# State-space chunks: the skip and carried rows added by VectorE in place of a product with the identity, and the gated rows turned between the taps and z

## The chip, the cores and the metric

The kernel runs on one core of one Trainium2 chip. The metric is the time of one launch on the device in microseconds (us), lower is better. Names: TensorE is PE (its weight loads are PEld), VectorE is DVE, ScalarE is ACT, GpSimd is POOL, SyncE is SP. PSUM is the memory into which TensorE writes, in eight banks (`PS[:, bank, ...]`); SBUF is the rest of the memory on the chip.

## What is computed

The reference is one block on x of shape (8, 1024, 128) in float32: attention, a layer of experts, a state-space layer (of the Mamba-2 form), and the layer of experts again, each added to x. The change lies in the state-space layer only. Cut to it:

```python
zxbcdt = einsum('bld,ed->ble', x, W_in)            # z, xBC, dt
dt = softplus(dt + dt_bias)
xBC = silu(conv4(xBC) + conv_b)                    # xs, B, C
def step(h, inp):                                  # over the 1024 rows
    h = h * exp(dt*A) + (dt * x_t) * B_t
    return h, einsum('bhpn,bn->bhp', h, C_t)
y = ys + D * xs                                    # the skip
y = y * silu(z)                                    # the gate
y = y * rsqrt(mean(y*y) + EPS) * norm_w
return einsum('ble,de->bld', y, W_out)
```

## The kernel before

The layer is done batch by batch (B = 8), and each batch in T = 8 chunks of P = 128 rows; n = 8b + t counts the chunks. Inside a chunk the scan becomes products of matrices, so `ys` has two parts: one from rows of the same chunk (`intra`) and one from the state carried into it (`inter`). There are H = 4 heads of 64 columns, DI = 256 together.

Each engine runs a hand-written list in order (`sequence` on each), and semaphores (`m_...`) join them; `wait_ge` waits for a count, and `reached` is the same, left out where the count is not positive. Within one iteration t, TensorE does for chunk t and its neighbours, in this order:

- `inter`: C times the carried state, into bank 6 (L1229, waits `m_h`)
- `turn` of chunk t-1: transposes its gated rows `yb` into bank 7 (L1260, L1261, waits `m_y4`)
- in some iterations work for the next batch: `m_rows_t2` (L917) at t = 0, `m_steps` (L924) at t = 1, `m_sums` (L932, needs `av` from VectorE's L1387) at t = 4
- `rows_in` of chunk t+1: four taps of the convolution folded into the projection of x (L1210, four matmuls) and z (L1212), into bank 2
- `leave` of chunk t-1: the output product (L1265, L1266, waits `m_ytc`)
- `m_project` (L950) at t = 0, 1, 4, 5: the channels B or C of half a batch, into bank 0 or 7. For the second channel group it waits until VectorE has taken all taps of the first from that bank (`m_cn`)
- `state`: what the chunk adds to the carried state (L1254)
- `intra`: first the identity times `xD` (L1240), then for each head its own rows (L1244), all accumulated in bank 5
- `front` of chunk t+1: C times B into bank 4 (L1221), B transposed (L1223).

GpSimd's `scaled_rows` writes `xdt` (L491), `xD` = D * xs (L493) and `xw` (L498). Its `joined` adds the rows from the carried state, `y1`, to `xD` for t > 0 (L505, signals `m_yx`). So `xD` holds skip and carried rows when the identity product takes it into PSUM.

VectorE's list in an iteration: `from_state` (L1847, `y1` from bank 6), `mixed` (L1840, writes `MT`, signals `m_mt`), `mean_square` (L1867) of chunk t-1, pieces of the softplus of the next batch at t = 1, 2, 3, taps of B and C (`m_tap`, L1399 and L1402) in six of the eight iterations, statistics of a later batch, `next_state` (L1856, signals `m_h`), `leave` (L1873, adds the output to X), `gated` (L1863, bank 5 times `zs` into `yb`, signals `m_y4`), the first tap (k, w = 0) of a projection at t = 0, 1, 4, 5, and `decay_scan` (L1833) for the next chunk.

ScalarE's list: `square` (L853) and `turned` (L847, copies the turned rows to SBUF, signals `m_ytc`) of chunk t-1, work for the next batch (at t = 1 `m_softplus_exp` with a table load, at t = 4 `m_decays`, L570 and L573, with table loads on both sides), `gates` of chunk t+1 (L835, L837: silu of the rows and of z), `m_last_tap` (L590, and its tail L593, signal `m_t3`) at t = 0, 1, 4, 5, and `channels` (L843).

Of the kernel before, what the change touches and what calls it, by code (L numbers as in the profile page):

```python
# [13 lines left out]
def hybrid_block_kernel(nc: bass.Bass, Q: bass.AP, rot_w: bass.AP, scale: bass.AP, bias: bass.AP,  # L14
# [11 lines left out]
    ALU = mybir.AluOpType  # L26
# [5 lines left out]
    T = S // P  # L32
# [6 lines left out]
    H = D_skip.shape[0]  # L39
    DI = W_out.shape[1]  # L40
# [10 lines left out]
    with ctx:  # L51
# [72 lines left out]
        def part(which, shape):  # L124
# [103 lines left out]
            a_pv a_oc a_ss a_nc a_cl a_pw a_fc a_x  # L228
            m_bn m_ag m_ve m_rs m_nm m_xn m_tr m_xf m_dp m_sp m_ex1 m_dt m_cs m_dec m_ea m_dq m_dc m_dw
            m_db0 m_db1 m_px m_t3 m_cn m_cv m_xz m_xs m_zs m_G m_bt m_xb m_L m_mt m_xdt m_xw m_xD m_hc m_in m_y1 m_yx m_ie  # L230
            m_st m_h m_y4 m_sq m_ms m_rr m_yt m_ytc m_o m_x m_pad o_done""".split()
        names += """f_bn f_ag f_ve f_rs f_nm f_xn f_tr f_xh f_xf f_xl f_gl f_lg f_th f_cw f_ct f_ctc
            f_h f_s f_g f_w f_hi f_lo f_o f_yc f_yb f_x f_wr f_c3""".split()
        for k in (0, 1):
# [8 lines left out]
        def reached(eng, sm, value):  # L243

            if not (isinstance(value, int) and value <= 0):
                eng.wait_ge(sm, value)
# [14 lines left out]
        def follow(b, t, par):  # L261

            return (b, t + 1, par) if t + 1 < T else (b + 1, 0, 1 - par)
# [91 lines left out]
        def _(pool):  # L355
# [127 lines left out]
            def scaled_rows(b, t, par):  # L483

                n = b * T + t
                x4 = xb[:, t % 2, 0:DI].rearrange("p (h e) -> p h e", h=H)
                pool.wait_ge(s["m_xs"], n + 1)
                reached(pool, s["m_ie"], n - 1)
                if t == 0:
                    pool.wait_ge(s["m_dec"], b + 1)  # L490
                pool.tensor_tensor(xdt[:, t % 2], x4, dtv[:, par, t, :].unsqueeze(2).broadcast_to([P, H, HD]),  # L491
                                   ALU.mult).then_inc(s["m_xdt"], 1)
                pool.tensor_tensor(xD[:, t % 2].rearrange("p (h e) -> p h e", h=H), x4,  # L493
                                   bc[:, R_D:R_D + H].unsqueeze(2).broadcast_to([P, H, HD]), ALU.mult).then_inc(s["m_xD"], 1)
                if t < T - 1:
                    pool.wait_ge(s["m_xdt"], n + 1)
                    reached(pool, s["m_st"], b * (T - 1) + t - 1)
                    pool.tensor_tensor(xw[:, t % 2], xdt[:, t % 2], dec[:, par, 1, t, :].unsqueeze(2).broadcast_to([P, H, HD]),  # L498
                                       ALU.mult).then_inc(s["m_xw"], 1)
# [409 lines left out]
        def _(pe):  # L909
# [289 lines left out]

            experts(0)  # L1200

            def rows_in(b, t, par):

                n = b * T + t
                reached(pe, s["m_zs"], n)
                if t % HT == 0:
                    pe.wait_ge(s["m_xf"], b * 2 + t // HT + 1)
                for w in range(TAPS):
                    c = slice(PADW - PAD + w + t * P, PADW - PAD + w + (t + 1) * P)
                    pe.matmul(PS[:, 2, 0:DI], xT2[:, par, c], wt[:, w, :], start=(w == 0), stop=(w == PAD))  # L1210
                c = slice(PADW + t * P, PADW + (t + 1) * P)
                pe.matmul(PS[:, 2, DI:2 * DI], xT2[:, par, c], wz[:], start=True, stop=True).then_inc(s["m_xz"], 1)  # L1212

# [18 lines left out]
            def intra(b, t):  # L1232

                n = b * T + t
                if t > 0:
                    pe.wait_ge(s["m_yx"], b * (T - 1) + t)
                else:
                    pe.wait_ge(s["m_xD"], n + 1)
                reached(pe, s["m_y4"], n)
                pe.matmul(PS[:, 5, 0:DI], ident, xD[:, t % 2, :], start=True, stop=False)  # L1240
                pe.wait_ge(s["m_mt"], n + 1)
                pe.wait_ge(s["m_xdt"], n + 1)
                for h in range(H):
                    m = pe.matmul(PS[:, 5, h * HD:(h + 1) * HD], MT[:, h, :], xdt[:, t % 2, h, :], start=False, stop=(h == H - 1))  # L1244
                m.then_inc(s["m_ie"], 1)

            def state(b, t):
                n = b * T + t
                pe.wait_ge(s["m_xw"], b * (T - 1) + t + 1)
                pe.wait_ge(s["m_xb"], n + 1)  # L1250
                reached(pe, s["m_h"], b * (T - 1) + t)
                if t > 0:
                    pe.wait_ge(s["m_y1"], b * (T - 1) + t)
                pe.matmul(PS[:, 6, DI:2 * DI], xb[:, t % 2, DI:DI + P], xw[:, t % 2].rearrange("p h e -> p (h e)"),  # L1254
                          start=True, stop=True).then_inc(s["m_st"], 1)

            def turn(n, t):
                pe.wait_ge(s["m_y4"], n + 1)
                reached(pe, s["m_x"], n)
                pe.transpose(PS[:, 7, 0:P], yb[:, t % 2, 0:P], ident)  # L1260
                pe.transpose(PS[:, 7, P:2 * P], yb[:, t % 2, P:2 * P], ident).then_inc(s["m_yt"], 1)  # L1261

            def leave(n):
                pe.wait_ge(s["m_ytc"], n + 1)
                pe.matmul(PS[:, 7, 2 * P:2 * P + D], yT[:, 0, :], woT[:, 0, :], start=True, stop=False)  # L1265
                pe.matmul(PS[:, 7, 2 * P:2 * P + D], yT[:, 1, :], woT[:, 1, :], start=False, stop=True).then_inc(s["m_o"], 1)  # L1266

            def sequence(b, par, first):
                last = isinstance(b, int) and b == B - 1
                for t in range(T):  # L1270
                    hf, c = divmod(t, HT)
                    n = b * T + t
                    nb, nh = (b, 1) if hf == 0 else (b + 1, 0)
                    more = not (last and hf == 1)
                    if t > 0:
                        inter(b, t)
                    if not (first and t == 0):
                        turn(n - 1, (t - 1) % T)
                    if not last:
                        if t == 0:  # L1280
                            m_rows_t2(b + 1, 0)
                        if t == 1:
                            m_steps(b + 1, 1 - par)
                        if t == 4:
                            m_sums(b + 1, 1 - par)
                    if not (last and t == T - 1):
                        rows_in(*follow(b, t, par))
                    if not (first and t == 0):
                        leave(n - 1)
                    if more and c < 2:  # L1290
                        m_project(nb, nh, c, par if hf == 0 else 1 - par)
                    if last and t == 2:
                        e_rows_t(NG, 1)
                    if last and t == 3:
                        pe.wait_ge(s["f_xh"], NG + 1)
                        e_gate(NG, PS[:, 1])
                    if last and t == T - 1:
                        e_gate_t(NG, 0, 0)
                    if t < T - 1:
                        state(b, t)  # L1300
                    intra(b, t)
                    if not last:
                        if t == 0:
                            m_rows_t2(b + 1, 1)
                        if t == 4:
                            m_decay_t(b + 1)
                    if not (last and t == T - 1):
                        front(*follow(b, t, par)[:2])
                if last:
                    pe.wait_ge(s["f_ctc"], 2 * NG + 2)  # L1310
                    e_hidden(NG, -3, 0)
                    turn(b * T + T - 1, T - 1)
                    leave(b * T + T - 1)
# [12 lines left out]
        def _(dve):  # L1326
# [523 lines left out]
            def next_state(b, t):  # L1850
# [3 lines left out]
                else:  # L1854
                    dve.wait_ge(s["m_hc"], b * (T - 2) + t)
                    dve.tensor_tensor(hst[:, (t + 1) % 2], heads(PS[:, 6, DI:2 * DI]), hc[:], ALU.add).then_inc(s["m_h"], 1)  # L1856

            def gated(n, t):
                dve.wait_ge(s["m_ie"], n + 1)
                dve.wait_ge(s["m_zs"], n + 1)  # L1860
                reached(dve, s["m_yt"], n - 1)
                reached(dve, s["m_sq"], n - 1)
                dve.tensor_tensor(yb[:, t % 2, :], PS[:, 5, 0:DI], zs[:, t % 2, :], ALU.mult).then_inc(s["m_y4"], 1)  # L1863
# [5 lines left out]
            def leave(n, t):  # L1869
                dve.wait_ge(s["m_rr"], n + 1)  # L1870
                dve.wait_ge(s["m_o"], n + 1)
                xt = X[:, n, :]
                dve.scalar_tensor_tensor(xt, PS[:, 7, 2 * P:2 * P + D], yrs[:, t:t + 1], xt, ALU.mult,  # L1873
                                         ALU.add).then_inc(s["m_x"], 1)

            def sequence(b, par, first, turn_no):
                last = isinstance(b, int) and b == B - 1
                for t in range(T):
# [25 lines left out]
                        next_state(b, t)  # L1904
                    if not (first and t == 0):
                        leave(n - 1, (t - 1) % T)
                    gated(n, t)
                    if t in (1, 2, 3) and not last:
                        m_softplus(b + 1, 1 - par, (2, 9, 15)[t - 1], (6, 12, 17)[t - 1])
# [65 lines left out]
```

## Time and profile before

| | us |
|---|---|
| median of 3 runs | 1480.62 (1477.02 to 1482.43) |
| the profiled execution | 1479.16 |
| its span | 1477.3 |
| TensorE busy in the span | 1400.9 (95%) |
| VectorE busy | 1131.6 (77%) |
| ScalarE busy | 906.4 (61%) |
| GpSimd busy | 755.1 (51%) |

The span runs from the first to the last instruction of the profiled execution, and what the run's own time has beside it lies before and behind. Busy shares are means over attention, two layers of experts and the state-space stage, which has different limits from the others. A matmul in float32 is issued twice; the rows count both (x2 for one of them, x8 for four). In the rows a start to the next start on the same engine tells what an instruction costs in a row of them, since they overlap; the duration alone is longer.

### The profile page before, as it was taken

Reading aid. Unit: us, or ns where it says so; the run is one execution under the profiler, and the core shown is the slowest. Engines: PE = TensorE matmul, PEld = TensorE weight load, DVE = VectorE, ACT = ScalarE, POOL = GpSimd, SP = SyncE. Lnnn points to the kernel's source line nnn. Section 1 sums busy time; section 2 is a strip of 40 time slices with the busy share of each in tenths; the row PEclk is TensorE's granted clock in tenths of the full one; section 3 lists DMA queues with packets and bytes.
Section 4 is the critical chain, followed back from the end, with each engine's and each line's share of the span. In section 5 each row is a group of like instructions: output and inputs, shape, how many; then the busy total and the mean of one; then the engine's idle time right before and its main releaser. Section 6 shows DMA issues by size and latency. Waiting matters only on the chain. (4 is left out here: it accounts for less than half of the span.)

```text
span 1477.3 us, 28293 instructions
## 1 busy us (share of the span) xinstructions
PE 1400.9 (95%) x7836; PEld 1180.1 (80%) x7836; DVE 1131.6 (77%) x3201; ACT 906.4 (61%) x1773; POOL 755.1 (51%) x802
## 2 busy tenths in 40 slices
PE   4999999998999999998999999999988999999998
PEld 3888888886888888775888788788776888888886
DVE  5676777767888888886877877876766888888885
ACT  3555555565777777776555556455434777777775
POOL 1230000015667767764545545555555776776675
PEclk9999999999999999999999999999999999999999
DMA  6000000003223322322011101101101332333232
GB/s 170 15 1 0 0 0 0 0 1 115 96 78 114 115 73 98 115 71 102 1 58 59 56 4 58 57 1 59 58 1 58 123 130 80 113 129 117 83 122 79
DMA packets 42268, 96.49 MB, mean 65 GB/s; under 512 B 4499, under 2 KB 24394, under 8 KB 41162
## 3 DMA queue, kind: packets, MB, share of 16 engines
q1 hardware_dynamic: 37964, 92.95, 18.0%
q10 hardware_dynamic: 4222, 2.60, 0.6%
q8 instruction: 34, 0.56, 0.2%
q14 instruction: 48, 0.39, 0.1%
HBM read 90.68 MB, written 4.85 MB: 65 GB/s over the span
## 5 line engine op out<-in xcount | busy, mean ns | idle before, releaser
L384 POOL TENSOR_TENSOR kl<-AF,kh 128x512 fp32r<-128x512 f32 x288 | 371.7, 1292 | 214.3 <-ACT kh L674 212.9
L1521 DVE SCALAR_TENSOR_TENSOR PS<-PS,b1n,AF 128x512 f32<-128x512 f32 x256 | 193.5, 756 | 84.2 <-ACT AF L665 81.2
L665 ACT ACTIVATE AF<-PS,b1n 128x512 f32<-128x512 f32 x288 | 198.3, 689 | 76.2 <-PE PS L290 75.4
L288 PE MATMUL PS<-AR,w1h 128*128 128x512 f32 x576 | 231.0, 401 | 6.6 <-DVE AF L1536 5.4
L290 PE MATMUL PS<-AR,w1l 128*128 128x512 f32 x576 | 227.5, 395 | 0.0
L289 PE MATMUL PS<-AR,w1h 128*128 128x512 f32 x576 | 227.0, 394 | 0.0
L674 ACT ACTIVATE kh<-AF 128x512 fp32r<-128x512 f32 x288 | 181.7, 631 | 61.0 <-PE PS L290 42.6
L1536 DVE TENSOR_TENSOR AF<-PS,AF 128x512 f32<-128x512 f32 x256 | 176.8, 691 | 10.9
L288 PEld LDWEIGHTS PS<-AR,w1h 128*128 128x128 f32 x576 | 108.4, 188 | 41.8 <-DVE AF L1536 16.1
L290 PEld LDWEIGHTS PS<-AR,w1l 128*128 128x128 f32 x576 | 108.3, 188 | 25.6
L288 PE MATMUL PS<-kh,w2h 128*128 128x512 f32 x288 | 122.6, 426 | 5.0 <-POOL kl L384 4.8
L289 PEld LDWEIGHTS PS<-AR,w1h 128*128 128x128 f32 x576 | 108.6, 188 | 23.5
L1120 PEld LDWEIGHTS PS<-AF 128*128 128x128 f32 x1024 | 122.9, 192 | 3.9
L1120 PE MATMUL PS<-AF 128*128 128x128 f32 x1024 | 124.7, 275 | 0.0
L1210 PE MATMUL PS<-wt,AF 128*128 128x256 f32 x512 | 122.3, 382 | 0.0
L764 ACT ACTIVATE AF<-PS,nbias 128x1024 f32<-128x1024 f32 x64 | 71.4, 1115 | 81.9 <-DVE nbias L1703 81.6
L1699 DVE TENSOR_REDUCE nmx<-PS 128x1 f32<-128x1024 f32 x64 | 78.3, 1224 | 50.5 <-PE PS L290 49.6
L290 PE MATMUL PS<-kh,w2l 128*128 128x512 f32 x288 | 113.4, 394 | 0.0
L289 PE MATMUL PS<-kl,w2h 128*128 128x512 f32 x288 | 113.3, 393 | 0.0
L505 POOL TENSOR_TENSOR xD<-y,xD 128x256 f32<-128x256 f32 x56 | 40.7, 727 | 121.3 <-DVE y L1847 121.3
L1210 PEld LDWEIGHTS PS<-wt,AF 128*128 128x128 f32 x512 | 92.4, 190 | 10.0
L428 POOL TENSOR_TENSOR nrm<-nrm,half 128x4 f32<-128x4 f32 x16 | 16.1, 1007 | 151.7 <-DVE nrm L1726 151.7
(273 smaller groups left out, 3158.6 us busy)
## 6 DMA issues: line engine op xcount, KB each, us to landing
AF<-cw_rows SPq DMA_DIRECT2D x128, 512.0 KB, 5.4
AF<-decay_rows SPq DMA_DIRECT2D x8, 2048.0 KB, 7.2
X<-in_L_attn_a_Q_dram SPq DMA_DIRECT2D x8, 512.0 KB, 4.1
out_dram<-X SPq DMA_DIRECT2D x16, 256.0 KB, 2.3
AF<-in_L_ffn_rw_dram ACTq DMA_DIRECT2D x1, 1024.0 KB
AF<-in_L_ffn_rw_dram ACTq DMA_DIRECT2D x1, 512.0 KB
cw_rows<-cwT SPq DMA_DIRECT2D x32, 16.0 KB
AF<-in_L_attn_b_W_in_dram ACTq DMA_DIRECT2D x1, 384.0 KB
```

The lines of the kernel that those rows point to most:

```text
L288: pe.matmul(dst, ah, bh, start=start, stop=False)
L289: pe.matmul(dst, ah, bl, start=False, stop=False)
L290: return pe.matmul(dst, al, bh, start=False, stop=stop)
L384: pool.tensor_tensor(gl[:, o, :], gw[:, p % 3, :], fp(gh[:, o, :]), ALU.subtract).then_inc(s["f_lo"], 1)
L665: act.activation(sil[:, o, :], PS[:, 2 * o, :], ACT.Silu, bias=b1[:, ORD[p], 0:1]).then_inc(s["f_s"], 1)
L674: act.activation(gh[:, o, :], gw[:, p % 3, :], ACT.Copy).then_inc(s["f_hi"], 1)
L764: act.activation(Pr[:, t % 2, :], PS[:, 2 * (t % 2):2 * (t % 2) + 2, :], ACT.Exp, bias=nbias[:, t:t + 1], accum_out=lsum[:, t:t + 1]).then ...
L1120: m = pe.matmul(PS[:, 6 + t % 2, 0:D], PT[:, t % 2, k * P:(k + 1) * P], vf[:, k, :], start=(k == 0), stop=(k == T - 1))
L1210: pe.matmul(PS[:, 2, 0:DI], xT2[:, par, c], wt[:, w, :], start=(w == 0), stop=(w == PAD))
L1521: m = dve.scalar_tensor_tensor(gw[:, 0, :] if p == 0 else h, h, b1[:, ORD[p], 1:2], sil[:, o, :], ALU.add, ALU.mult)
L1536: dve.tensor_tensor(gw[:, p % 3, :], PS[:, 2 * o + 1, :], cwB[:, par, e, :], ALU.mult).then_inc(s["f_w"], 1)
L1699: dve.tensor_reduce(nmx[:, t:t + 1], PS[:, 2 * (t % 2):2 * (t % 2) + 2, :], AX.XY, ALU.max, negate=True).then_inc(s["a_nm"], 1)
```

## The change

- `intra` on TensorE has no product with the identity. Each head's matmul starts and stops its own accumulation in bank 5.
- VectorE has a new function `skipped` ahead of `gated`: it waits for the head products and for `m_yx` (at t = 0 `m_xD`), adds `xD` to bank 5 in place and signals `m_ys`, for which `gated` waits.
- On TensorE, `turn` of chunk t-1 stands in `rows_in` between the four taps and z; `leave` of chunk t-1 stands behind `state`.
- GpSimd waits for `m_y4` of an earlier chunk before it writes `xD`, since VectorE now reads it.

```diff
@@ scaled_rows (gpsimd)
                                    ALU.mult).then_inc(s["m_xdt"], 1)
+                reached(pool, s["m_y4"], n - 1)
                 pool.tensor_tensor(xD[:, t % 2].rearrange("p (h e) -> p h e", h=H), x4,
@@ rows_in (tensor)
-            def rows_in(b, t, par):
+            def rows_in(b, t, par, between=None):
...
                     pe.matmul(PS[:, 2, 0:DI], xT2[:, par, c], wt[:, w, :], start=(w == 0), stop=(w == PAD))
+                if between is not None:
+                    turn(*between)
                 c = slice(PADW + t * P, PADW + (t + 1) * P)
@@ intra (tensor)
                 n = b * T + t
-                if t > 0:
-                    pe.wait_ge(s["m_yx"], b * (T - 1) + t)
-                else:
-                    pe.wait_ge(s["m_xD"], n + 1)
                 reached(pe, s["m_y4"], n)
-                pe.matmul(PS[:, 5, 0:DI], ident, xD[:, t % 2, :], start=True, stop=False)
                 pe.wait_ge(s["m_mt"], n + 1)
                 pe.wait_ge(s["m_xdt"], n + 1)
                 for h in range(H):
-                    m = pe.matmul(PS[:, 5, h * HD:(h + 1) * HD], MT[:, h, :], xdt[:, t % 2, h, :], start=False, stop=(h == H - 1))
+                    m = pe.matmul(PS[:, 5, h * HD:(h + 1) * HD], MT[:, h, :], xdt[:, t % 2, h, :], start=True, stop=True)
                 m.then_inc(s["m_ie"], 1)
@@ sequence (tensor)
-                    if not (first and t == 0):
-                        turn(n - 1, (t - 1) % T)
+                    turned = None if first and t == 0 else (n - 1, (t - 1) % T)
...
                     if not (last and t == T - 1):
-                        rows_in(*follow(b, t, par))
-                    if not (first and t == 0):
-                        leave(n - 1)
+                        rows_in(*follow(b, t, par), turned)
+                    else:
+                        turn(*turned)
...
                     if t < T - 1:
                         state(b, t)
+                    if turned is not None:
+                        leave(n - 1)
                     intra(b, t)
@@ vector
+            def skipped(b, t):
+                n = b * T + t
+                dve.wait_ge(s["m_ie"], n + 1)
+                if t > 0:
+                    dve.wait_ge(s["m_yx"], b * (T - 1) + t)
+                else:
+                    dve.wait_ge(s["m_xD"], n + 1)
+                dve.tensor_tensor(PS[:, 5, 0:DI], PS[:, 5, 0:DI], xD[:, t % 2, :], ALU.add).then_inc(s["m_ys"], 1)
+
             def gated(n, t):
-                dve.wait_ge(s["m_ie"], n + 1)
+                dve.wait_ge(s["m_ys"], n + 1)
...
+                    skipped(b, t)
                     gated(n, t)
```

How it moves instructions is seen in one iteration t = 5. TensorE before, from `inter` to the head products:

```order
L1229 MATMUL PS<-AF 128x256 [waits m_h]
L1260 MATMUL PS<-mk,yb 128x128 [waits m_x,m_y4]
L1261 MATMUL PS<-mk,yb 128x128
L1210 MATMUL PS<-wt,AF 128x256 [waits m_zs]
L1210 MATMUL PS<-wt,AF 128x256 x3
L1212 MATMUL PS<-wz,AF 128x256
L1265 MATMUL PS<-woT,yT 128x128 [waits m_ytc]
L1266 MATMUL PS<-woT,yT 128x128
L950 MATMUL PS<-AF,wx 128x512 [waits m_t3,m_cn]
L1254 MATMUL PS<-xw,AF 128x256 [waits m_h,m_y1,m_xb,m_xw]
L1240 MATMUL PS<-xD,mk 128x256 [waits m_y4,m_yx]
L1244 MATMUL PS<-AF 128x64 [waits m_xdt,m_mt]
```

And now (a line of the changed kernel lies one to three off, so L1232 is `inter`, L1211 the taps, L1215 z, L951 the projection, L1252 `state`, L1242 the head products):

```order
L1232 MATMUL PS<-AF 128x256 [waits m_h]
L1211 MATMUL PS<-wt,AF 128x256 [waits m_zs]
L1211 MATMUL PS<-wt,AF 128x256 x3
L1258 MATMUL PS<-mk,yb 128x128 [waits m_x,m_y4]
L1259 MATMUL PS<-mk,yb 128x128
L1215 MATMUL PS<-wz,AF 128x256
L951 MATMUL PS<-AF,wx 128x512 [waits m_t3,m_cn]
L1252 MATMUL PS<-xw,AF 128x256 [waits m_h,m_y1,m_xb,m_xw]
L1263 MATMUL PS<-woT,yT 128x128 [waits m_ytc]
L1264 MATMUL PS<-woT,yT 128x128
L1242 MATMUL PS<-AF 128x64 [waits m_xdt,m_mt,m_y4]
L1242 MATMUL PS<-AF 128x64 x3
```

The two transpositions have moved behind the taps and the output product behind `state`, and L1240 is gone; the wait for `m_y4` of bank 5 stands at the head products.

VectorE before, from `next_state` of chunk 4 to `mixed` of chunk 5:

```order
L1856 TENSOR_TENSOR AF<-PS,hc 128x256 [waits m_hc,m_st]
L1873 SCALAR_TENSOR_TENSOR X<-PS,yrs,X 128x128 [waits m_o,m_rr]
L1863 TENSOR_TENSOR yb<-PS,AF 128x256 [waits m_yt,m_sq,m_zs,m_ie]
L1399 SCALAR_TENSOR_TENSOR AF<-PS,cw,AF 128x509 [waits m_cn,m_t3]
L1833 SCALAR_TENSOR_TENSOR AF<-AF,eye 128x512 [waits m_mt]
L1847 TENSOR_TENSOR y<-PS,dec 128x256 [waits m_yx,m_in]
L1840 TENSOR_TENSOR AF<-AF,PS 128x512 [waits m_ie,m_L,m_G]
```

And now:

```order
L1855 TENSOR_TENSOR AF<-PS,hc 128x256 [waits m_hc,m_st]
L1881 SCALAR_TENSOR_TENSOR X<-PS,yrs,X 128x128 [waits m_o,m_rr]
L1864 TENSOR_TENSOR PS<-PS,xD 128x256 [waits m_yx,m_ie]
L1871 TENSOR_TENSOR yb<-PS,AF 128x256 [waits m_yt,m_sq,m_zs,m_ys]
L1398 SCALAR_TENSOR_TENSOR AF<-PS,cw,AF 128x509 [waits m_cn,m_t3]
L1832 SCALAR_TENSOR_TENSOR AF<-AF,eye 128x512 [waits m_mt]
L1846 TENSOR_TENSOR y<-PS,dec 128x256 [waits m_yx,m_in]
L1839 TENSOR_TENSOR AF<-AF,PS 128x512 [waits m_ie,m_L,m_G]
```

The addition L1864 stands ahead of the gated product (L1871), which waits for it; the first tap, which waits for ScalarE's `m_t3`, and the scan stand behind both.

## Rows read from the trace of the kernel before

**Rows 1.** Table of stretches, the state-space stage; columns: stretch, length, each engine's busy time (instructions), granted clock, DMA share, GB/s.
```profile
706.00:1124.00 418.00, 393.40 (x2327) 337.30 (x2326) 317.31 (x853) 214.56 (x579) 226.04 (x362) 0.99 0.09 36
```

**Rows 2.** Order of time, VectorE, one batch (start us, us, row, [idle before]).
```profile
865.25 0.42 DVE L1863 TENSOR_TENSOR yb<-PS,AF 128x256 f32<-128x256 f32 x1 [0.58 <-PE PS L1244]
...
873.63 0.42 DVE L1863 TENSOR_TENSOR yb<-PS,AF 128x256 f32<-128x256 f32 x1 [0.50 <-PE PS L1244]
...
881.26 0.41 DVE L1863 TENSOR_TENSOR yb<-PS,AF 128x256 f32<-128x256 f32 x1
...
886.59 0.41 DVE L1863 TENSOR_TENSOR yb<-PS,AF 128x256 f32<-128x256 f32 x1
...
906.76 0.41 DVE L1863 TENSOR_TENSOR yb<-PS,AF 128x256 f32<-128x256 f32 x1
...
918.21 0.42 DVE L1863 TENSOR_TENSOR yb<-PS,AF 128x256 f32<-128x256 f32 x1 [0.58 <-PE PS L1244]
```

**Rows 3.** Order of time, from the gated product of chunk 4 to that of chunk 5.
```profile
893.52 0.42 DVE L1863 TENSOR_TENSOR yb<-PS,AF 128x256 f32<-128x256 f32 x1 [0.50 <-PE PS L1244]
...
893.86 0.73 DVE L1399 SCALAR_TENSOR_TENSOR AF<-PS,cw,AF 128x509 f32<-128x509 f32 x1
...
896.68 1.52 DVE L1399 SCALAR_TENSOR_TENSOR AF<-PS,cw,AF 128x510 f32<-128x510 f32 x2
...
898.33 1.12 PE L950 MATMUL PS<-AF,wx 128*128 128x512 f32 x2 [1.14 <-DVE AF L1399]
...
901.18 0.42 DVE L1863 TENSOR_TENSOR yb<-PS,AF 128x256 f32<-128x256 f32 x1 [0.59 <-PE PS L1244]
```

**Rows 4.** Order of time, TensorE, chunk 3.
```profile
881.14 0.70 PE L1229 MATMUL PS<-AF 128*128 128x256 f32 x2 [1.05 <-DVE AF L1856]
...
881.90 0.27 PE L1261 MATMUL PS<-mk,yb 128*128 128x128 f32 x1
882.01 1.89 PE L1210 MATMUL PS<-wt,AF 128*128 128x256 f32 x8
883.74 0.59 PE L1212 MATMUL PS<-wz,AF 128*128 128x256 f32 x2
884.17 0.38 PE L1265 MATMUL PS<-woT,yT 128*128 128x128 f32 x2
...
885.05 0.59 PE L1240 MATMUL PS<-xD,mk 128*128 128x256 f32 x2
885.48 1.00 PE L1244 MATMUL PS<-AF 128*128 128x64 f32 x8
```

**Rows 5.** Order of time, TensorE, the turn of chunk 7's rows.
```profile
912.14 0.33 PE L1260 MATMUL PS<-mk,yb 128*128 128x128 f32 x1 [0.21 <-DVE yb L1863]
```

**Rows 6.** Order of time, chunk 1, the last tap piece and the projection.
```profile
870.39 0.21 DVE L1402 SCALAR_TENSOR_TENSOR AF<-tail,cw,AF 128x1 f32<-128x1 f32 x1
...
870.87 0.59 PE L950 MATMUL PS<-AF,wx 128*128 128x512 f32 x1
```

**Rows 7.** Order of time, chunk 4, VectorE's L1387 and ScalarE.
```profile
887.14 0.19 DVE L1387 TENSOR_TENSOR av<-dtv,negA 128x32 f32<-128x32 f32 x1
...
887.55 0.39 ACT L847 ACTIVATE yT<-PS 128x256 f32<-128x256 f32 x1
...
891.96 0.69 ACT L590 ACTIVATE AF<-PS,cw 128x512 f32<-128x512 f32 x1 [0.37 <-PE PS L950]
...
892.54 0.17 ACT L593 ACTIVATE tail<-PS 128x3 f32<-128x3 f32 x1
```

**Rows 8.** Order of time, TensorE, its two longest waits around the stage.
```profile
680.00 0.63 PE L932 MATMUL PS<-av,mk 128*128 128x32 f32 x4 [2.29 <-DVE av L1387]
...
1083.15 1.22 PE L950 MATMUL PS<-AF,wx 128*128 128x512 f32 x1 [3.46 <-DVE AF L1402]
```

**Rows 9.** Groups by line, VectorE, the last batch from 1090 to 1124.
```profile
L1863 DVE TENSOR_TENSOR yb<-PS,AF 128x256 f32<-128x256 f32 x5 | 2.1, 425 | 3.3 <-PE PS L1244 3.3
```

**Rows 10.** Table of stretches, behind the wait at 1083.15.
```profile
1083.00:1086.00 3.00, 2.85 (x5) 1.64 (x6) 0.09 (x1) 0.69 (x1) 1.22 (x3) 0.50 0.00 0
```

More of the change, by code:

```diff
@@ L230, in hybrid_block_kernel @@
             m_db0 m_db1 m_px m_t3 m_cn m_cv m_xz m_xs m_zs m_G m_bt m_xb m_L m_mt m_xdt m_xw m_xD m_hc m_in m_y1 m_yx m_ie
-            m_st m_h m_y4 m_sq m_ms m_rr m_yt m_ytc m_o m_x m_pad o_done""".split()
+            m_st m_h m_ys m_y4 m_sq m_ms m_rr m_yt m_ytc m_o m_x m_pad o_done""".split()
         names += """f_bn f_ag f_ve f_rs f_nm f_xn f_tr f_xh f_xf f_xl f_gl f_lg f_th f_cw f_ct f_ctc
```

## The prediction

> **What bounds the kernel now.** I read the table of stretches first, and then the order of time of VectorE, TensorE and ScalarE. The table says: the state-space stage takes 418 us, TensorE is busy in 393.40 of them and VectorE in 317.31 [rows 1]. That looks like a TensorE stage, and an average can hide that single chunks have other limits. So the next view is the order of VectorE's gated products (L1863), one for each chunk of 128 rows, over one batch from 865.25 to 918.21 [rows 2]. I call the time from one gated product to the next a chunk's length. The reader is to look at the bracket at a row's end. Where it names TensorE (L1244), VectorE stood idle 0.50 to 0.59 us for the four head products, and TensorE set the pace. Where there is none, VectorE came late itself. The lengths are: chunk 1 8.38 us, chunk 2 7.63, chunk 3 5.33, chunk 4 6.93, chunk 5 7.66 [rows 2, 3], chunk 6 5.58, and chunks 7 and 0 together 11.45; the sum is 52.96, and every batch but the last repeats the pattern. The products that end chunks 2, 3 and 6 have no bracket: there VectorE has no slack at all. TensorE even waits for it, 1.05 us before the carried-state product L1229 [rows 4] and 1.14 us before the projection L950 in chunk 5, for the taps on VectorE [rows 3]. So about half of the chunks already hang on VectorE or on a loop through it.
>
> **What each edit costs.**
>
> *The product with the identity goes.* In TensorE's order it takes from 885.05 to 885.48, so 0.43 us of TensorE; the head products behind it take their 1.0 us as before [rows 4]. Sixty-four chunks make 27.5 us of TensorE, and this is the whole possible gain. Its wait for the joined rows (`m_yx`) goes to VectorE. The head products still need `m_mt`, which comes from L1840, right behind L1847 that feeds the join; so where TensorE waited for the join it now waits nearly as long for `m_mt`.
>
> *VectorE gets an addition of 128x256 with one operand and the result in PSUM.* No row has just this form. The nearest is the gated product itself, also 128x256 from PSUM and SBUF: 0.42 us [rows 2]. An instruction that does not need the one before it starts early: the tap at 893.86 begins 0.34 us after the 0.42 us product. One that waits for the one before it does not: two dependent taps of some 0.74 us take 1.52 together [rows 3]. The gated product now waits for the addition (`m_ys`), so I take 0.44 us for it; the bounds are 0.34 and 0.5. The Trainium skill (VectorE: DVE Perf Modes, "The DRAIN you can't avoid") says that a semaphore between two VectorE instructions costs nothing extra; by that the addition would cost 0.34, and the sum below would be some 3 us smaller. The dependent taps here speak for the longer value.
>
> *The transpositions (turn) move behind four taps, the output product (leave) behind the state product.* At best this removes the wait for the gated rows, 0.21 us in its row at 912.14, a little more counted from the transposition before it [rows 5]. But ScalarE copies the turned rows first in each chunk and does all its other work behind that copy. The copy now starts some 2 us later in a chunk.
>
> *GpSimd's new wait* (`m_y4` of the chunk before the last) is covered: it asks for a gated product that TensorE already had to see before the rows which GpSimd scales existed. I cost it at nothing; uncovered, it would hold GpSimd's L493, with VectorE's addition behind it.
>
> **Chunk by chunk**, one steady batch:
> - Chunk 1. The projection started at 870.87; the last piece of its taps on VectorE ended at 870.60 [rows 6], and in chunk 5 the projection followed its tap (896.68 + 1.52) by 0.13 [rows 3]. So it could have started at 870.73, and VectorE had 0.14 us to spare. The addition takes 0.44: +0.30. Leave, now behind the projection, takes the place of the identity product.
> - Chunks 2, 3 and 6. VectorE has no gap: +0.44 each, 1.32 together. What TensorE saves turns into waiting.
> - Chunk 4. TensorE first forms the sums of the decays (L932), which need `av` (L1387) from VectorE, 0.55 us after the gated product [rows 7]; this is 0.44 later, and the turn (two transpositions, each 0.11 to the next start [rows 4]) no longer fills that wait but follows it, while 0.43 of identity goes: +0.20.
> - Chunk 5. Here a new wait appears. In chunk 4 ScalarE copied the turned rows at 887.55, then did two table loads and the decays, the gates of the next chunk, and only then the last tap and its tail, until 892.71, of which 0.37 was a wait for the projection [rows 7]. That is 4.8 us of work behind the copy. VectorE's first tap needed this result only at 893.86 [rows 3]: 1.15 to spare. In the changed kernel the copy starts behind the `av` wait (ended 0.74+0.44 = 1.18 after the start of the addition), 0.7 of sums (four of the six matmuls L932 take 0.63 [rows 8]), 1.8 of taps (1.73 for their matmuls [rows 4]) and the transpositions: 4.15 us after it, against 0.96 before. So the tail is ready at 8.95, the chunk (7.13) is over, and the tap starts 1.8 us into the next one in place of 0.34: +1.46. All behind it slides: scan, L1840, two taps, the projection.
> - Chunks 7 and 0. TensorE sets the pace with room on VectorE: minus 0.44 for the identity and 0.1 for the gated rows, plus 0.2 because leave now follows the turn closely and waits for the copy: -0.35. Chunk 0: -0.44 and the wait for the gated rows [rows 5], some 0.4 with what lies before the idle stretch: -0.8.
>
> Chunks 1 to 7 add 0.30+1.32+0.20+1.46-0.35 = 2.93 us, in batches 0 to 6: +20.5. Chunk 0 of batches 1 to 7: -5.6. In chunk 0 of the first batch -0.4. The last batch has less on VectorE, and its gated products wait for TensorE (3.3 us in five) [rows 9]: six chunks gain 0.43, and chunk 1, where the projection waits 3.46 for VectorE [rows 8], loses 0.44: -2.2. The sum is **+12.3 us**. The profiled execution took 1479.16 us (span 1477.3), which makes 1491.5; it lies 1.5 below the median of the runs, 1480.62, so I forecast **1492 us**.
>
> **The rivals.**
>
> *The clock falls each batch* (slower still). In chunk 5 the taps wait for the late gates until 1.1 us after the start of the addition; with 1.73 for the taps, 0.22 and 0.43 for turn and z [rows 4] TensorE is done at 3.5, and the projection starts at 4.81+1.46 = 6.27: an idle time of some 2.8 us. The trace has 2.29 us idle before L932 with no drop, and 3.46 us idle before L950 of the last batch [rows 8]. Behind the longer one the granted clock is 0.50 [rows 10], the level of 1.2 GHz and not 2.4, and the first half of L950 has 1.22 us against 0.59 [rows 6]. 2.8 lies between. A drop costs the part from the projection to the gated product, 2.85 us at full clock [rows 3], nearly again; some 2.5 us. Four drops make 1502, seven 1509. The Trainium skill (TensorE: Matmul & The Clock Gate, "HAM oscillation — how this bites in real kernels") describes a kernel in which such waits throttle TensorE in every repetition; by that rule all seven batches pay, 1509.
>
> *ScalarE is not late* (no change that can be measured). If the tail in chunk 4 is ready in time, chunk 5 costs 0.44 in place of 1.46, 7.1 us less; with 0.34 for the addition, another 3. That gives 1481 to 1485. For it speaks that 1.15 us of slack exists; against it that ScalarE's order is fixed and the copy moves by 3.2.
>
> *TensorE was the bound after all* (faster). The mechanism: VectorE's additions fall into its 0.5 us waits for the head products and its waits for the state product, which now comes 0.44 earlier, and in chunks 2, 3 and 6 the late point is TensorE's wait and not VectorE's. Then every chunk where TensorE sets the pace keeps its 0.43: with half of them, 1479.2 - 14 = 1465; with all 64, 1452. It decides where VectorE has over 0.44 us idle per chunk that is not spent in waiting for what it itself delays. The missing brackets in rows 2 speak against it.
>
> *The change does not do what it says*: the order of instructions on the engines shows the identity gone on TensorE and the addition on VectorE, so this gets no chance.
>
> **Numbers.** 0.5%, or 7.4 us, is about what a measurement of this kernel tells from no change. Forecast 0.41 (1484 to 1497), clock 0.23, ScalarE in time 0.22, faster 0.14. The forecast's low edge and the third case lie within 0.5%, so faster 0.13, same 0.24, slower 0.63. The range 1474 to 1508 takes in the third case and six drops of the clock, and leaves out most of the faster one. The slower cases' own range is 1485 to 1508.
>
> **What would show it.** Right: the lengths of chunks 2, 3 and 6 near 8.07, 5.77 and 6.0, of chunk 5 near 9.1 with the first tap of VectorE waiting for ScalarE's L593 (now a line lower), and of chunks 7 and 0 together near 10.3; L950's wait in chunk 5 near 2.8 us. Wrong: gated products all waiting for TensorE, or no wait of a tap for ScalarE. If chunks 2 and 3 get shorter, the faster rival is true. A granted clock below 1.00 in batches 0 to 6 is the clock rival.

## The result, and the profile after

The changed kernel takes 1508.68 us (median; 1503.34 to 1511.51), the kernel before 1481.43 us beside it. The ratio is 1.0181, with a 95% interval of 1.0160 to 1.0202: slower by more than the 0.5% that the prediction took as measurable, and 0.7 us beyond the upper end of the range. The profiled execution took 1506.14 us, its span is 1504.3, 27.0 more than before.

The table of stretches (columns as in [rows 1]), the stage in the changed kernel:

```profile
709.00:1151.00 442.00, 384.66 (x2198) 318.08 (x2198) 348.62 (x915) 211.94 (x579) 231.90 (x361) 0.97 0.09 34
```

TensorE is busy 9 us less than in [rows 1] and VectorE 31 us more, and the stage is 24 us longer. The granted clock is 0.97 on the mean.

The order of time of VectorE in batch 4, which had the full clock throughout (the lines that end the chunks, with one gated product, L1871). The addition is L1864; it starts where the gated product started before, so from one to the next is a chunk's length as in [rows 2, 3]:

```profile
937.59 0.43 DVE L1864 TENSOR_TENSOR PS<-PS,xD 128x256 f32<-128x256 f32 x1 [0.30 <-PE PS L1242]
...
946.39 0.43 DVE L1864 TENSOR_TENSOR PS<-PS,xD 128x256 f32<-128x256 f32 x1 [0.31 <-PE PS L1242]
...
946.86 0.43 DVE L1871 TENSOR_TENSOR yb<-PS,AF 128x256 f32<-128x256 f32 x1
...
954.98 0.42 DVE L1864 TENSOR_TENSOR PS<-PS,xD 128x256 f32<-128x256 f32 x1
...
960.34 0.42 DVE L1864 TENSOR_TENSOR PS<-PS,xD 128x256 f32<-128x256 f32 x1
...
967.52 0.43 DVE L1864 TENSOR_TENSOR PS<-PS,xD 128x256 f32<-128x256 f32 x1 [0.29 <-PE PS L1242]
...
976.62 0.43 DVE L1864 TENSOR_TENSOR PS<-PS,xD 128x256 f32<-128x256 f32 x1 [0.30 <-PE PS L1242]
...
982.68 0.41 DVE L1864 TENSOR_TENSOR PS<-PS,xD 128x256 f32<-128x256 f32 x1
...
987.25 0.43 DVE L1864 TENSOR_TENSOR PS<-PS,xD 128x256 f32<-128x256 f32 x1 [0.31 <-PE PS L1242]
...
993.03 0.43 DVE L1864 TENSOR_TENSOR PS<-PS,xD 128x256 f32<-128x256 f32 x1 [0.42 <-PE PS L1242]
```

An addition costs 0.43 us, and 0.47 from its start to that of the gated product. Against the forecast, chunk by chunk (us; the last column is the sum of the eight):

| | 1 | 2 | 3 | 4 | 5 | 6 | 7 | 0 | sum |
|---|---|---|---|---|---|---|---|---|---|
| before | 8.38 | 7.63 | 5.33 | 6.93 | 7.66 | 5.58 | 4.82 | 6.63 | 52.96 |
| forecast | 8.68 | 8.07 | 5.77 | 7.13 | 9.12 | 6.02 | 4.47 | 5.83 | 55.09 |
| after, full clock | 8.80 | 8.59 | 5.36 | 7.18 | 9.10 | 6.06 | 4.57 | 5.78 | 55.44 |

Where chunk 5 comes from, in the order of time of chunks 4 and 5 (ScalarE's copy L848, its tail L594; VectorE's tap; the projection L951):

```profile
964.51 0.38 ACT L848 ACTIVATE yT<-PS 128x256 f32<-128x256 f32 x1 [2.76 <-PE PS L1259]
...
969.01 0.18 ACT L594 ACTIVATE tail<-PS 128x3 f32<-128x3 f32 x1
...
969.33 0.75 DVE L1398 SCALAR_TENSOR_TENSOR AF<-PS,cw,AF 128x509 f32<-128x509 f32 x1 [0.91 <-ACT tail L594]
...
973.75 0.69 PE L951 MATMUL PS<-AF,wx 128*128 128x512 f32 x1 [2.50 <-DVE AF L1398]
```

The copy starts 4.17 us after the addition at 960.34, 0.96 before [rows 7, 2]. The tap starts 1.81 us into chunk 5, 0.34 before [rows 3], and waits for ScalarE.

The other batches have nearly the same lengths but for places where the clock fell; the largest other difference is chunk 0 behind batch 2, 6.33 us in place of 5.78 at full clock. Chunk 5 takes 10.19, 10.35, 10.41 and 10.57 us in batches 0, 1, 2 and 5, and chunk 3 takes 7.14 and 7.10 in batches 1 and 2. Here is TensorE in chunk 5 of batch 2, and then the table of stretches: one behind that projection, and one in chunk 5 of batch 4, around its projection (the granted clock is the third number from the end):

```profile
861.50 1.12 PE L951 MATMUL PS<-AF,wx 128*128 128x512 f32 x2 [2.50 <-DVE AF L1398]
862.46 0.73 PE L1252 MATMUL PS<-xw,AF 128*128 128x256 f32 x2
862.98 0.64 PE L1263 MATMUL PS<-woT,yT 128*128 128x128 f32 x2
...
863.84 1.81 PE L1242 MATMUL PS<-AF 128*128 128x64 f32 x8
```

```profile
863.00:865.50 2.50, 2.50 (x14) 2.50 (x12) 0.78 (x2) 0.41 (x2) 0.87 (x2) 0.50 1.01 419
973.50:976.00 2.50, 2.25 (x13) 1.73 (x13) 0.57 (x3) 0.75 (x2) 2.16 (x5) 1.00 1.03 406
```

The head products take 1.81 us there and 1.0 at full clock. The wait before the projection is 2.50 in both batches; in one the clock falls behind it (0.50 is the level of 1.2 GHz), in the other it does not.

So the 27.0 us of the span divide like this. From the first addition (first gated product) to that of chunk 0 in the last batch it is 394.89 us against 369.48, +25.4: seven times 55.44-52.96 makes 17.4. The remaining 8.0 are the clock but for some 0.4: in e4 below, whose clock does not fall there, the same stretch is 7.6 us shorter. The last batch gives 1.2 back (47.56 against 48.73). The other 2.7 arise ahead of the first gated product, where the change has moved next to nothing. 1.5 of them arise by 692, behind the wait of TensorE for `av` that [rows 8] shows with 2.29 us and no fall. Here it is in the changed kernel, with the granted clock behind it, and then the same stretch in the kernel before:

```profile
680.17 0.63 PE L933 MATMUL PS<-av,mk 128*128 128x32 f32 x4 [2.28 <-DVE av L1386]
```

```profile
681.90:685.30 3.40, 3.40 (x9) 2.45 (x8) 1.58 (x3) 1.00 (x2) 1.28 (x1) 0.50 0.00 0
```

```profile
681.90:685.30 3.40, 3.40 (x15) 2.44 (x14) 2.44 (x5) 2.46 (x4) 1.28 (x1) 1.00 0.00 0
```

The other 1.2 arise in front of 709, and from 690 to 706 the granted clock was 0.89 here and 1.00 in the trace before.

### The profile page after: what moved, and what is told of

Same layout as the page of the kernel before. It is cut to its first block and busy times, and to the rows that moved or that the text cites. A ratio compares the mean times of both kernels' runs of the same rounds, so it can differ in the third digit from the quotient of the medians.

```text
span 1504.3 us, 28100 instructions
## 1 busy us (share of the span) xinstructions
PE 1395.1 (93%) x7708; PEld 1162.7 (77%) x7708; DVE 1164.0 (77%) x3265; ACT 903.7 (60%) x1773; POOL 761.8 (51%) x802
## 3 DMA queue, kind: packets, MB, share of 16 engines
HBM read 90.68 MB, written 4.85 MB: 64 GB/s over the span
## 5 line engine op out<-in xcount | busy, mean ns | idle before, releaser
L1211 PE MATMUL PS<-wt,AF 128*128 128x256 f32 x512 | 127.9, 394 | 1.7 <-ACT AF L838 1.7
L1211 PEld LDWEIGHTS PS<-wt,AF 128*128 128x128 f32 x512 | 98.5, 197 | 17.7 <-ACT AF L838 4.5
```

## The experiments

All ratios are to the kernel before, run on the same chip. The chunk lengths are read like those above, in a batch without a fall of the clock where there is one. The edits are to the changed kernel.

**e1: the addition alone.** TensorE's order is put back.

```diff
-                        rows_in(*follow(b, t, par), turned)
-                    if turned is not None:
-                        leave(n - 1)
+                        turn(n - 1, (t - 1) % T)
+                        rows_in(*follow(b, t, par))
+                        leave(n - 1)
```

> The addition on VectorE in place of the identity, TensorE's order as before the change. My theory (VectorE's addition lengthens chunks 2, 3 and 6, ScalarE's late copy comes from the order alone): no tap waits for ScalarE in chunk 5, the gated rows are waited for 0.44 us longer in chunks 7 and 0, which eats the identity's 0.43 there. Per batch +1.1 to +1.6 us, so 1.005 to 1.009 of the kernel before. If the order of TensorE is what helps and the addition is what costs: above 1.015. If TensorE were the bound: below 1.

Measured: 1.0126 (1.0109 to 1.0142), above what I expected. No tap waits for ScalarE. Chunks 1 to 7 and 0 in batch 4: 8.36, 8.09, 6.88, 6.98, 7.65, 6.05, 4.85, 6.65. Chunks 7 and 0 gained nothing, as expected: TensorE now waits for the gated rows (12.6 us in 44 places, 0.8 in 4 before). What I had not expected is chunk 3, 6.3 to 7.8 in every batch and 5.3 before; in batch 3:

```profile
888.44 1.22 PE L1232 MATMUL PS<-AF 128*128 128x256 f32 x2 [1.68 <-DVE AF L1854]
...
889.97 3.62 PE L1211 MATMUL PS<-wt,AF 128*128 128x256 f32 x8
```

```profile
888.00:892.00 4.00, 3.56 (x9) 2.65 (x10) 3.90 (x12) 1.50 (x4) 1.09 (x2) 0.50 0.01 2
```

A wait of 1.68 us goes with half clock: the taps take 3.62 us, 1.89 before [rows 4]. All seven batches have a wait of 1.62 to 1.68 us there and a fall of the clock beside it. Chunk 3 is 10 us longer over seven batches than 5.36 each would make, and this lifts the ratio over what I expected.

**e2: the order alone.** The identity is kept, and the addition and GpSimd's wait are gone.

```diff
+                pe.matmul(PS[:, 5, 0:DI], ident, xD[:, t % 2, :], start=True, stop=False)
-                    skipped(b, t)
-                dve.wait_ge(s["m_ys"], n + 1)
+                dve.wait_ge(s["m_ie"], n + 1)
```

> Turn between taps and z, leave behind state; the identity stays, no addition. My theory: the copy of the turned rows is late in chunk 4, VectorE's first tap of chunk 5 waits about 1 us for ScalarE, the output product now lies behind the projection that waits for VectorE (+0.4 in chunks 1 and 5), -0.4 in chunk 0; per batch about +1.4, and some drops of the clock in chunk 5: 1.007 to 1.014. If the order were free or a gain and all cost came from the addition: 0.995 to 1.001.

Measured: 1.0134 (1.0115 to 1.0153). Chunks in batch 4: 8.77, 8.06, 5.14, 7.21, 9.10, 5.35, 5.22, 6.21. Summed waits of VectorE for ScalarE's tail:

```profile
DVE AF L1402 <- ACT tail L593: 6.3, 7, 1.0
```

Seven waits of up to 1.0 us, 6.3 together, and chunk 5 is 9.10 without any addition, 7.65 in e1. The order is at fault for all of chunk 5's growth. The two ratios are alike, and the costs behind them are not: at full clock the order adds 2.1 us to a batch, and the addition alone, with chunk 3 at 5.36, 1.0; 10 us of e1 are the clock. In the profiled execution of e2, 5.5 of the 23.5 us over the kernel before lie ahead of the first gated product. The order gains 0.4 us in chunk 0 and 0.2 each in chunks 3 and 6; chunks 1, 2 and 7 grow by 0.4 each and chunk 4 by 0.3.

**e3: the turn early in iteration 4 only.**

```diff
+                    if t in (4,):
+                        turn(*turned)
-                        rows_in(*follow(b, t, par), turned)
+                        rows_in(*follow(b, t, par), None if t in (4,) else turned)
```

> The changed kernel, but in iteration 4 the turn stands where it stood, ahead of the sums and taps. My theory: the tap's wait for ScalarE's tail (7 x 0.9 us) goes, chunk 5 falls from 9.1 to about 8.1, the projection's wait of 2.5 us to about 1.5, so the clock has less reason to fall there: 7 us less without the clock, 10 to 13 with it, ratio about 1.010. If ScalarE's lateness does not set chunk 5: no change, 1.018.

Measured: 1.0067 (1.0050 to 1.0084), 1490.41 us. Chunk 5 is 8.09 in batch 4, the tap starts straight behind the gated product, and the wait before the projection is 2.0 and not 2.5. The move of two transpositions in one chunk of eight was worth 17 us by the ratios, and 15.0 between the two profiled executions. 13.0 of these lie in the first seven batches: 7.1 by the length of chunk 5 at full clock, 1.5 by that of chunk 4 (6.96 and not 7.18), and 4.4 by the clock, which fell in chunk 5 only in batches 2 and 6 and in chunk 3 nowhere.

**e4: useless transpositions in TensorE's waits.**

```diff
+            def filler(n, count):
+                pe.wait_ge(s["m_xb"], n + 1)
+                for _ in range(count):
+                    pe.transpose(PS[:, 3, 0:P], upto, ident)
...
+                    if t == 3 and not last:
+                        filler(n, 10)
                     if t > 0:
                         inter(b, t)
...
+                    if t == 5 and not last:
+                        filler(n, 20)
                     if more and c < 2:
                         m_project(nb, nh, c, par if hf == 0 else 1 - par)
+                    if t == 2 and not last:
+                        filler(n, 12)
```

> The changed kernel with useless transpositions on TensorE in its three waits for VectorE: 20 ahead of the projection in chunk 5, 12 ahead of state in chunk 2, 10 ahead of inter in chunk 3 (0.11 us each, so 2.2, 1.3 and 1.1 us, in idle time). If the drops of the clock cost what I read from chunk lengths (8 us of the profiled run): granted clock 1.00 in batches 0 to 6, chunk 5 near 9.1 and chunk 3 near 5.4 in every batch, ratio about 1.012. If the clock is not a cause: the same or slower, 1.018 to 1.022.

Measured: 1.0124 (1.0107 to 1.0141). All seven batches have chunk 5 at 9.02 to 9.10 and chunk 3 at 5.0 to 5.4, all other chunks as in the changed kernel at full clock (but 6.58 for chunk 0 behind batch 2), and the clock is full in the stage until the last batch (first line here, of e4; second, the changed kernel):

```profile
706.00:1097.00 391.00, 371.32 (x2293) 311.57 (x2292) 314.11 (x814) 194.82 (x526) 207.31 (x324) 1.00 0.10 39
```

```profile
706.00:1104.00 398.00, 349.79 (x1995) 288.98 (x1994) 313.15 (x813) 194.54 (x526) 206.33 (x324) 0.97 0.10 38
```

More work on TensorE made the kernel some 8 us faster: 8.4 by the ratios and 7.5 between the profiled executions, whose first seven batches differ by 7.6. The falls of the clock are a cause by themselves, and idle time brings them.

**e5: neither identity nor addition.** `skipped` keeps its waits and loses its instruction; the skip and the carried rows are left out.

```diff
-                dve.tensor_tensor(PS[:, 5, 0:DI], PS[:, 5, 0:DI], xD[:, t % 2, :], ALU.add).then_inc(s["m_ys"], 1)
-                dve.wait_ge(s["m_ys"], n + 1)
```

> The changed kernel without VectorE's addition: neither it nor the product with the identity is there, so the skip and the carried rows are left out of the result (the waits for them stay). My theory: chunks 1, 2, 3, 4 and 6 fall by the 0.46 us of the addition (to about 8.35, 8.15, 4.9, 6.7, 5.6), chunks 7 and 0 stay (4.6, 5.8), chunk 5 stays at 9.1 because ScalarE sets it: about 15 us below the changed kernel at full clock, ratio 1.002 to 1.008. If TensorE bounded the stage, all of the identity's 27.5 us would be gained here: 0.98.

Measured: 1.0078 (1.0063 to 1.0093). Chunks in batch 4: 8.35, 8.24, 5.05, 6.87, 10.59, 5.25, 4.58, 5.78. Chunks 1, 2, 3, 4 and 6 fall by 0.3 to 0.8, and 7 and 0 stay. Chunk 5 stays at 9.02 in batch 0, and takes 10.5 to 10.8 in the six others, all with half clock behind the same 2.5 us wait. Even with both costs gone, the kernel is slower than before: the new order alone does that, by the waits and by the falls of the clock. Without a fall (batch 0) the eight chunks take 53.10 us, 52.71 before, though TensorE has eight products with the identity less to do.

**e6: the addition twice.** The skip and the carried rows count double.

```diff
                 dve.tensor_tensor(PS[:, 5, 0:DI], PS[:, 5, 0:DI], xD[:, t % 2, :], ALU.add).then_inc(s["m_ys"], 1)
+                dve.wait_ge(s["m_ys"], 2 * n + 1)
+                dve.tensor_tensor(PS[:, 5, 0:DI], PS[:, 5, 0:DI], xD[:, t % 2, :], ALU.add).then_inc(s["m_ys"], 1)
```

> The changed kernel with the addition done twice (skip and carried rows count twice in the result): a dose of VectorE's cost. My theory: +0.46 us in chunks 1, 2, 3, 4 and 6, about nothing in 7, 0 and 5 (ScalarE's lateness moves along with chunk 4), so +2.3 per batch, +16 and more drops of the clock: 1.029 to 1.034. If the addition were hidden behind TensorE: 1.018 to 1.020.

Measured: 1.0348 (1.0333 to 1.0363), so 23 us over the changed kernel. Chunks in batch 3: 9.28, 8.90, 5.83, 7.65, 9.10, 6.51, 4.58, 5.78, 2.3 more than in the changed kernel. The dose shows where VectorE bounds: +0.4 to 0.5 in chunks 1, 3, 4 and 6, nothing in 5, 7 and 0. Chunk 2 gives no clean answer: 9.02 in batches 1, 2 and 4, and 8.43 in 0, 5 and 6, less than the 8.59 with one addition. Of the 25.5 us between the two profiled executions 17.3 lie in the first seven batches, near seven times 2.3. The others lie in the last batch (3.2), ahead of the first addition (2.2) and behind the last (2.8), and I have not shown what brings them.

**e7: the turn early in iterations 1 and 4.** As e3, with `(1, 4)`.

> The changed kernel with the turn ahead of the taps in iterations 1 and 4. Beyond e3: ScalarE's gates and GpSimd's three products come earlier in chunk 1 and no longer run beside VectorE's small softplus instructions. My theory: chunk 2 falls from 8.59 to about 8.1 (as with the addition alone), so 3.6 us less than e3, ratio 1.004. If chunk 2's excess came from something else: as e3, 1.0067.

Measured: 1.0072 (1.0057 to 1.0087). Chunk 2 is 8.09 in batch 4 and 7.96 to 8.10 in all, so 0.5 less. First ScalarE, GpSimd and VectorE at the start of chunk 2 in the changed kernel, engine by engine, then the same place in e7:

```profile
945.95 0.38 ACT L836 ACTIVATE AF<-PS 128x256 f32<-128x256 f32 x1
...
946.41 0.61 POOL L491 TENSOR_TENSOR AF<-AF,dtv 128x256 f32<-128x256 f32 x1 [4.31 <-PE PS L1242]
946.98 0.62 POOL L494 TENSOR_TENSOR xD<-AF,bc 128x256 f32<-128x256 f32 x1
...
948.13 0.62 POOL L511 TENSOR_TENSOR hc<-AF,dec 128x256 f32<-128x256 f32 x1
...
947.20 0.44 DVE L1367 TENSOR_SCALAR sp<-sp 128x32 f32<-128x32 f32 x1
...
948.28 0.51 DVE L1373 TENSOR_TENSOR sp<-sp 128x32 f32<-128x32 f32 x1
```

```profile
769.59 0.61 POOL L511 TENSOR_TENSOR hc<-AF,dec 128x256 f32<-128x256 f32 x1 [0.23 <-DVE AF L1857]
...
771.09 0.17 DVE L1369 TENSOR_SCALAR sp<-sp 128x32 f32<-128x32 f32 x1
...
771.91 0.19 DVE L1375 TENSOR_TENSOR sp<-sp 128x32 f32<-128x32 f32 x1
```

Beside GpSimd's products the same two small instructions take 0.44 and 0.51 us, alone 0.17 and 0.19. Each ends 0.04 us behind the end of the GpSimd product that had started before it (947.64 and 947.60, 948.79 and 948.75), and so it is, by 0.04 to 0.05, wherever this trace and those of e2 and e6 have them at 0.35 or more: they wait for that product. The reciprocal between them takes 0.35 in both. GpSimd starts at 946.41, 0.08 us behind ScalarE's late gate (L836); the bracket names TensorE's head products of chunk 1, but by the code GpSimd needs only those of chunk 0 here. In e2, without the addition and without GpSimd's new wait, the two take 0.36 and 0.51, so the order alone does it. The whole did not gain over e3, since the clock fell in chunk 5 of four batches here (9.7 against 8.1) and of two in e3, though both wait the same 2.0 us.

**e8: the parts where they pay.** The addition in chunk 7 and the last batch, the late turn and leave in iterations 7 and 0 and the last batch.

```diff
+                add = t == T - 1 or (isinstance(b, int) and b == B - 1)
+                if not add:
+                    pe.matmul(PS[:, 5, 0:DI], ident, xD[:, t % 2, :], start=True, stop=False)
...
+                    late = last or t in (0, T - 1)
+                    if turned is not None and not late:
+                        turn(*turned)
...
+                    if last or t == T - 1:
+                        skipped(b, t)
```

> The addition on VectorE only in chunk 7 and in the whole last batch, the identity elsewhere; turn between taps and z and leave behind state only in iterations 7 and 0 and in the last batch. My theory: chunks 1 to 6 as before the change, chunk 7 about 4.6 (before 4.8) and chunk 0 about 6.2 (before 6.6), the last batch 1 us less: 5 to 6 us below the kernel before, 0.996. If the late turn or the addition costs anywhere that I don't see: 1.000 or above.

Measured: 0.9989 (0.9978 to 1.0000), 1478.37 us. A batch takes 52.3 us, 0.65 less than before, all of it in chunks 7 and 0; the other chunks are as before. The gain in the stage's first seven batches is there in the trace, 4.5 us, and the whole is hardly told from no change and short of what I expected. The last batch took 49.4 us and not 48.7. Its chunk 1, behind a wait of 4.36 us with half clock, takes 12.58 us and took 12.48 before; the loss is in chunk 5, 8.49 against 6.80, where TensorE waits 2.17 us (0.90 before) for VectorE ahead of the state product and the clock falls a second time. The wait, and the stretch behind it:

```profile
1108.13 0.67 PE L1260 MATMUL PS<-xw,AF 128*128 128x256 f32 x2 [2.17 <-DVE y L1859]
```

```profile
1109.00:1112.00 3.00, 3.00 (x16) 3.00 (x15) 1.29 (x4) 0.00 (x0) 2.60 (x5) 0.50 0.00 0
```

**e9: e8 with 30 useless transpositions in that wait.**

```diff
+                    if last and t == 1:
+                        filler(n, 30)
```

> e8 with 30 useless transpositions (3.3 us) in the last batch's wait of 4.4 us ahead of the projection of chunk 1, where the clock fell in every kernel so far. My theory: the clock stays at 1.00 there, the part from the projection to the product that ends the chunk takes 2.9 and not 5.4 us: 2.5 us less than e8, ratio about 0.997. If idle time does not bring the drop: as e8, 0.999.

Measured: 0.9953 (0.9940 to 0.9966), 1474.52 us, the only kernel here whose whole interval lies below 1; at 0.47% it is still just under the 0.5% that the prediction took as measurable. The projection of the last batch, in e8 and then in e9:

```profile
1080.30 1.22 PE L951 MATMUL PS<-AF,wx 128*128 128x512 f32 x1 [4.36 <-DVE AF L1414]
```

```profile
1082.25 0.70 PE L951 MATMUL PS<-AF,wx 128*128 128x512 f32 x1 [1.10 <-DVE AF L1421]
```

The chunk takes 10.42 us, 12.58 in e8: 2.2 of the 3.9 us between the two medians. The fall in chunk 5 of the last batch stays, and where the rest comes from I have not shown.

**e10: e7 with useless transpositions in the waits** (15 in chunk 5, 10 in 2, 10 in 3, 30 in the last batch).

> e7 (early turn in iterations 1 and 4) with useless transpositions in TensorE's waits (15 ahead of the projection in chunk 5, 10 in chunk 2, 10 in chunk 3, 30 in the last batch). ScalarE's lateness, GpSimd beside the softplus and the clock's drops are all gone then; what stays is the addition itself and the output product behind the projection. My theory: every batch 53.75 us against 52.96, the last batch 3 to 4 us shorter than before: 1481 to 1483, ratio 1.001 to 1.003. If something else costs too: above 1.005.

Measured: 1.0018 (1.0010 to 1.0027), 1482.99 us. Batches 1 and 4 take 53.75 and 53.74 us. With ScalarE, GpSimd and the clock put right, what is left of the change (the addition for the identity, and the new order elsewhere) still costs 0.8 us per batch, 5.6 in the first seven, and gives 2.1 back in the last (46.6 against 48.73).

## Why the prediction was wrong

The side was right and the time not: 1492 was forecast, 1508.68 measured, 27 us over the kernel before where 11 to 12 were forecast. Two steps failed: the clock, which the sum took as full, and chunk 2, where GpSimd's part was taken as nothing.

- *Chunk 5*, the largest term, held: 9.12 forecast and 9.10 measured, copy at 4.15 and 4.17, tap at 1.8 and 1.81. e2 and e3 show its cause. The projection's wait is 2.5, not 2.8.
- *Chunks 1, 4, 6, 7 and 0* held within 0.12 us, and the addition, 0.44 in the forecast, measured 0.47. By the sentence of the Trainium skill (VectorE: DVE Perf Modes, "The DRAIN you can't avoid") that the semaphore costs nothing extra, it was to be 0.34. The trace does not agree for an instruction that waits for the one before it: the gated product starts 0.47 us after the addition. The dependent taps were the better guide.
- *Chunks 2, 3 and 6: +0.44 each* is the step that failed for chunk 2, which grew by 0.96. I took GpSimd's part as nothing and looked only at whether its new wait was covered. That ScalarE's late gates push GpSimd's products beside VectorE's small instructions I did not follow; e7 gives 0.5 us back. Chunk 3 grew by 0.03 and not 0.44. "No slack at all" was wrong there: a missing bracket at the gated product hid an idle time two instructions further up, at `next_state`. Here it is before, and then in the changed kernel, where it is gone:

```profile
885.99 0.42 DVE L1856 TENSOR_TENSOR AF<-PS,hc 128x256 f32<-128x256 f32 x1 [0.29 <-issue]
```

```profile
959.75 0.41 DVE L1855 TENSOR_TENSOR AF<-PS,hc 128x256 f32<-128x256 f32 x1
```

  In sum the chunks cost 17.4 us in place of 14.9 in the stage's first seven batches.
- *The clock stays full* is the step that moved the time out of the range. I put its fall aside as a rival at 0.23, on a bracket between waits of 2.29 us without a fall and 3.46 with one [rows 8]. The bracket was of no use. In the changed kernel its lower end, the same wait in the same place, has half clock behind it; the clock fell beside 1.68 us in e1 and behind 2.0 in e3, and the same 2.4 to 2.5 ahead of the projection brought a fall in four batches of seven. That the 8 us are near the rival's four drops (10) is in part luck: a fall in chunk 5 costs 0.9 to 1.6 us, with what chunk 6 gives back, and not 2.5, and chunk 3, where I had not looked, has 3.5. e4 shows the whole. The 2.7 us ahead of the first gated product lie in code that the change hardly touches. The runs of one kernel differ by up to 8 us, and I have not shown how much of that is the clock.
- *The last batch* gave 1.2 us back with chunk 0 apart, 2.2 forecast.
- The rival that TensorE bounds everything is refuted by e5: without identity and addition the kernel stays above 1, and so do its chunks at full clock. The rival that ScalarE is in time is refuted by the 0.91 us wait.

With both steps right the sum is 12.3+2.5+8.0 = 22.8 us, which makes 1502 for the profiled execution and lies in the range. The profiled execution took 1506.14, in the range too; the 2.7 us ahead of the stage and 1.0 of the last batch are most of the rest, and the median of four runs lies 2.5 above it.

Open: why chunk 3's 0.29 us of idle time stood there before (the trace shows no releaser), and what decides whether a wait of 1.6 to 2.5 us brings the clock down in one batch and not in the next.

## What to carry to other kernels

A product moved from a busy engine to a less busy one costs its full length wherever the receiving engine has no gap, and gains only where the giving one sets the pace (here chunks 7 and 0); measure both chunk by chunk, as e6's double dose does. A step moved later on one engine drags everything that stands behind its consumer in another engine's list: here two transpositions delayed a copy, and behind the copy stood table loads, a tap and GpSimd's work. And TensorE's time saved in front of a wait is not only lost but can bring the clock down, so that useless work in the wait makes a kernel faster (e4, e9). One trace in which a wait brings no fall is no bound: the next kernel had a fall behind the same wait.

## What was unexpected of the hardware

Half clock came beside or behind waits of 1.68, 2.0 and 2.5 us, and full clock stayed behind others of 2.0, 2.29 and 2.5: the length of a wait does not tell. The wait of 2.3 us for `av` ahead of the stage, the same in all twelve traces, is followed by a fall in six. The Trainium skill (TensorE: Matmul & The Clock Gate, "HAM oscillation — how this bites in real kernels") describes a kernel whose waits of some 3 to 5 us for a DMA throttle TensorE in every repetition. The waits above are shorter. The traces agree that idle waits bring a fall (e4) but not that each does: four of seven ahead of the projection in the changed kernel, six of seven in e5, two of seven in e3, and seven of seven beside the shorter waits of chunk 3 in e1.

Two of VectorE's instructions, 0.17 and 0.19 us alone, took 0.44 and 0.51 because they ended only with the GpSimd product that was under way (e7), while a reciprocal of the same size between them kept its 0.35.
